# Moving a gelu beside four parts of a feed-forward product, and a chunk's row loads behind the first placements

**Profiler page.** How to read it: one execution, slowest core, us unless ns; L and a number is a source line. 1 busy time by engine, 2 the same in 40 slices (tenths; PEclk the granted TensorE clock), 3 DMA queues, 4 the chain that set the end, 5 groups by cost and what they waited for, 6 DMA issues and landing times.

```text
span 1294.1 us, 21960 instructions
## 1 busy us (share of the span) xinstructions
PE 1147.2 (89%) x7608; PEld 396.1 (31%) x7608; DVE 846.2 (65%) x2940; ACT 701.4 (54%) x948; POOL 419.7 (32%) x414
## 2 busy tenths in 40 slices
PE   4788888989898898998999999899998899899978
PEld 1222222422234222242322224322242224322445
DVE  3666876787777978735787776677764867483112
ACT  8244654466654766675455454555545555556631
POOL 3322210141001401023323222663624755565820
PEclk8566998999998989997799999899998999899988
DMA  4703000300003010001101300013000000000000
GB/s 147 193 27 81 15 2 1 50 26 25 1 1 50 2 50 2 1 2 32 21 2 50 50 1 2 1 35 65 2 1 9 2 1 1 10 1 1 1 9 9
DMA packets 36031, 31.75 MB, mean 25 GB/s; under 512 B 4049, under 2 KB 35409, under 8 KB 35921
## 3 DMA queue, kind: packets, MB, share of 16 engines
q1 hardware_dynamic: 35920, 30.36, 10.3%
HBM read 16.33 MB, written 13.63 MB: 23 GB/s over the span
## 4 chain that ended last, share of the span: by engine, by line
PE 63%; issue 17%; DVE 10%; ACT 7%; DMA 1%; SPq 1%; POOL 1%; DVEq 0%; ACTq 0%; POOLq 0%
PE psum L801 14%; PE psum L783 11%; PE psum L907 8%; PE psum L915 8%; PE psum L765 7%; PE psum L820 6%; DVE above_out L1125 5%; ACT probs L1004 3%; DVE max_parts L1125 2%; PE psum L937 2%; PE psum L890 1%; PE psum L852 1%; PE psum L839 1%; PE psum L880 1%; DMA q_rows<-max_rows 1%
## 5 line engine op out<-in xcount | busy, mean ns | idle before, releaser
L1125 DVE CUSTOM_DVE_ANT_0 above_out<-psum,above 128x512 bf16<-128x512 f32 (+3 forms) x1280 | 721.7, 607 | 321.2 <-PE psum L765 316.1
L1004 ACT ACTIVATE probs<-psum 128x1024 f32<-128x1024 f32 (+3 forms) x746 | 580.9, 794 | 534.0 <-PE psum L783 531.7
L765 PE MATMUL psum<-k_rows,q_rows 48*128 48x512 bf16 (+3 forms) x1280 | 401.5, 375 | 59.8 <-DVE max_parts L1125 46.7
L783 PE MATMUL psum<-q_rows,k_rows 51*128 51x512 bf16 (+3 forms) x1280 | 381.6, 370 | 22.9 <-ACT probs L1004 18.0
L602 POOL TENSOR_SCALAR_AFFINE_SELECT probs<-probs 128x512 f32<-128x512 f32 x128 | 81.7, 638 | 445.9 <-ACT probs L1004 445.9
L783 PEld LDWEIGHTS psum<-q_rows,k_rows 51*128 51x128 bf16 x1280 | 95.0, 94 | 402.0 <-issue 193.4
L616 POOL TENSOR_TENSOR k_rows<-k_rows,probs 128x2048 f32<-128x2048 f32 x36 | 163.3, 4537 | 47.4 <-ACT probs L1004 44.7
L801 PE MATMUL psum<-probs,va_mem 128*32 128x512 f32 (+3 forms) x1280 | 163.4, 585 | 5.2 <-ACT sums L1011 5.2
L801 PE MATMUL psum<-probs,v_b 128*32 128x512 f32 (+3 forms) x1280 | 156.0, 560 | 0.9 <-ACT sums L1011 0.9
L765 PEld LDWEIGHTS psum<-k_rows,q_rows 48*128 48x128 bf16 x1280 | 96.2, 95 | 180.6 <-DVE max_parts L1125 152.2
L1125 DVE DVE_READ_ACCUMULATOR2_ANT max_parts<- 128x1 f32 x1280 | 106.1, 83 | 0.1
(11 more groups left out here) (88 smaller groups left out, 628.8 us busy)
## 6 DMA issues: line engine op xcount, KB each, us to landing
q_rows<-rows_b_q SPq DMA_DIRECT2D x8, 384.0 KB, 6.2
k_rows<-rows_b_k SPq DMA_DIRECT2D x8, 384.0 KB, 9.9
q_rows<-rows_a_q SPq DMA_DIRECT2D x6, 384.0 KB, 6.2
k_rows<-rows_a_k SPq DMA_DIRECT2D x6, 384.0 KB, 9.2
rows_a_q<-hidden SPq DMA_DIRECT2D x4, 384.0 KB, 2.6
rows_a_k<-hidden SPq DMA_DIRECT2D x4, 384.0 KB, 3.3
w_sb<-in_w SPq DMA_DIRECT2D x2, 768.0 KB, 10.8
rows_b_q<-hidden SPq DMA_DIRECT2D x4, 384.0 KB, 2.6
```

Of the source, the lines that this page charges most:

```text
L765: nc.tensor.matmul(bank[RING_BANK[e][0]][:, 0:w], q_rows[rows, (CHUNKS * layer + c) % 2, u, i * P:(i + 1) * P], k_rows[rows, key_slot(laye ...
L783: done = nc.tensor.matmul(bank[score_bank(n, h)][:, 0:w], k_rows[rows, key_slot(layer, kt // TPC), u, kt % TPC * P:(kt % TPC + 1) * P], q_ ...
L1004: nc.scalar.activation(probs[:, n % SLOTS, first:end, 0:w], psum[:, b:b + end - first, 0:w], ACT.Exp, scale=HD ** -0.5 if JOBS[j][0] == 0 ...
L1125: nc.vector.tensor_tensor_reduce(above_out[:, FREED[e] % 2, 0:w], bank[RING_BANK[e][0]][:, 0:w], mask, 1.0, -3e38, ALU.add, ALU.max, max_p ...
```

**Old kernel.**

| | before |
|---|---|
| time, median of 3 (us) | 1292.7 (1292.57 to 1294.63) |
| profiled execution: its time, its span (us) | 1295.84, 1294.1 |
| busy: TensorE, VectorE, ScalarE, GpSimd | 89%, 65%, 54%, 32% |
| chain that ended last | TensorE 63%, issue 17%, VectorE 10%, ScalarE 7% |
| exponentials (L1004), busy us and count | 580.9, 746 |
| second feed-forward products (L915), busy us and count | 101.8, 768 |

**Computes.**

```
x = x + attn_a(layernorm(x))  # 16 heads of width 8, causal softmax, output product
x = x + ffn(layernorm(x))     # relu(x@sw1+sb1)@sw2 + one of two experts picked per token, hidden 512
x = x + attn_b(layernorm(x))  # x + gelu(o)@Wf + bf; q is x itself, values are 512 wide
x = x + ffn(layernorm(x))     # the same weights again
```

**Modification.** The gelu of a chunk of the second attention layer leaves `project_out` and stands within `up_and_down` of the feed-forward chain before it (f = 3, 4 and 5 for the chunks 0, 1 and 2), after four of its eight `down` parts. The other four parts (24 products of 128x128 by 128x128) are put into one slot, the step after the gelu's. The last chunk's gelu stays in the tail. A bound on the start of later chains is left out, and two chain ends move. The norms of the chunks 2 and 3 move from steps -8 and -4 to -4 and -2, and with them the projections that follow by four steps. The second chunk's rows, until now loaded in one go ahead of all placements, are loaded by quads: the first behind the first placement, the other three behind the second.

```diff
-CHAIN_ENDS = [52, 100, 150, 205, 246, 280, 318]
+CHAIN_ENDS = [52, 100, 150, 205, 250, 285, 318]
+
+LAST_DOWNS = 4
...
-        out.append((step, what, i, part))
+        for p in range(part, 2 * TPC) if what == "down" and part == LAST_DOWNS and CHUNKS - 1 <= i < 2 * CHUNKS - 2 else (part,):
+            out.append((step, what, i, p))
         return step
...
     def up_and_down(f):
+
         i = NORMS.index(("f", f))
+        c = f - CHUNKS + 1
         return ([("turn", i, 0, 1), ("gate", f, 0, 1)] + [("up", f, m, 1) for m in range(HCH)]
-                + [("down", f, part, 1) for part in range(2 * TPC)])
+                + [("down", f, part, 1) for part in range(LAST_DOWNS)]
+                + ([("gelu", c, 0, 1), ("down", f, LAST_DOWNS, 1)] if 0 <= c < CHUNKS - 1 else
+                   [("down", f, part, 1) for part in range(LAST_DOWNS, 2 * TPC)]))
...
     def project_out(c):
-        return [("gelu", c, 0, 2)] + [("project", CHUNKS + c, part, 1) for part in range(TPC)]
+        return [("project", CHUNKS + c, part, 1) for part in range(TPC)]
...
-    put(-RAMP, "norm", 2)
-    put(-RAMP + TPC // 2, "norm", 3)
-    t = -RAMP + NORM_STEPS
+    put(-4, "norm", 2)
+    put(-2, "norm", 3)
+    t = -4 + NORM_STEPS
...
     for c in range(1, CHUNKS - 1):
-        t = max(t, FIRST[QUADS * (CHUNKS + c + 1)] + LAG + OUT_LAG[1] + 1)
         t = spread(project_out(c), t, 0)
...
-    for what, i, part, _ in project_out(CHUNKS - 1) + norm("f", 2 * CHUNKS - 1) + up_and_down(2 * CHUNKS - 1):
+    for what, i, part, _ in [("gelu", CHUNKS - 1, 0, 2)] + project_out(CHUNKS - 1) + norm("f", 2 * CHUNKS - 1) + up_and_down(2 * CHUNKS - 1):
         put(TAIL, what, i, part)
...
+        def rows_loaded(layer, c):
+
+            return 64 * (layer + (c > 0) + (QUADS - 1) * (c == 1))
...
             sync_store_rows(sp, 0, 1)
-            sync_load_rows(sp, 0, 1, 0, HEADS // 2)
             for t in STEPS:
                 for j in range(len(JOBS)):
                     if MAX_STEP[j] + TURN_LAG == t:
                         sync_place(sp, j)
+                        for q in {0: (0,), 1: (1, 2, 3)}.get(j, ()):
+                            sync_load_rows(sp, 0, 1, 2 * q, 2 * q + 2)
...
                 elif q == 0:
-                    pe.wait_ge(s[f"rows{c}"], 64 * (layer + (c > 0)))
+                    pe.wait_ge(s[f"rows{c}"], rows_loaded(layer, c))
```

**After the run.** Change in run time: -1.5%.

The changed kernel took 1270.05 us (median of four, 1269.82 to 1272.87) against 1293.66 us (median of four, 1292.57 to 1306.90): the ratio is 0.9848, with a 95% interval of 0.9808 to 0.9887. That is 23.6 us less, inside the forecast range and more than the 14.5 us forecast.

A forecast was written before the change was run, and what follows sets the result against it. TensorE's queue was taken as the bound (63% TensorE, 17% issue time in the chain of waits). Three gelus at 3.5 us (10.5 us) plus 4 us net at the start gave 14.5 us: 1278 us, 8 times in 10 within 1268 to 1288.

The forecast's parts named there:

- ScalarE's detour: At each gelu ScalarE loads a table, runs four activations and reloads the exponential's table; TensorE stands idle for 4.56 us.
- the parts are 3.06 us and leave 1.5 us of the hole: At three gelus, 24 second products put 3.06 us of work from busy steps into the hole, of which 1.5 us stays.
- the clock gives about 0.5 us per gelu: At three gelus, a shorter hole keeping the clock up saves about 1 us each, of which half is counted.
- the first job's row maxima, placed ahead of the second chunk's row loads, let the first score start 5 to 6 us earlier: At the start, earlier placement and fewer statistics before the first maxima bring the first score some 5 to 6 us earlier.
- the projections moved into the steps cost part of it, 4 us net: Third-chunk projections move from the ramp into the steps and cost part of the start's gain back, leaving 4 us net.
- rows of the second chunk might come too late: Three quads of rows miss the second chunk's maxima at step 6, 15 us of waiting: 1297 us; chance of slower 0.07.

**Why the prediction was right, and where its sum was off.**

The main cause of the 23.6 us is the work put beside the gelus. With that part of the change alone the kernel took 1274.61 us against 1292.31 us, 17.7 us less. In the traces of the kernel before and of the change, the stretch with the three gelus (steps 204 to 292) went from 372.0 to 350.0 us. With the rest of the change in place and only the four `down` parts taken back to slots of their own, the stretch took 372.0 us again, and the kernel's time was 0.9975 of the time before (interval 0.9940 to 1.0010).

**That ScalarE's detour (the table of the gelu, four activations, the exponential's table again) leaves TensorE idle, and that work fits there: right.** Before, TensorE waited 4.56, 5.01 and 4.85 us at the three gelus. After, the four parts run while ScalarE loads its tables and takes its four activations, and no score product waits behind them.

**That the parts are 3.06 us and leave 1.5 us of the hole: wrong.** The prediction took a row of 12 instructions (1.53 us) for 12 of the 24 products of the code. Each such float32 product stands as two instructions in the trace, so those 12 were one part of six products; the four parts are 48 instructions and took 5.62 us. So the hole was filled to its end, and TensorE's idle time in the stretch fell by 13.6 us where 3 x 3.06 = 9.2 us was forecast.

**That the clock gives about 0.5 us per gelu: far too small.** Before, TensorE stood idle for 4.5 us at the first gelu; its granted clock, 1.00 ahead of it, was 0.89 on the mean of that hole and 0.50 (its lower level, 1.2 GHz) over the next 5.5 us. After, it stayed at 1.00 (2.4 GHz) through the same place. Windows of before (window, length, busy time of TensorE, its weight loads, VectorE, ScalarE and GpSimd, granted clock, DMA share and GB/s):

```profile
810.00:819.00 9.00, 8.72 (x68) 2.59 (x66) 7.22 (x33) 5.92 (x7) 5.01 (x2) 1.00 0.00 1
819.50:824.00 4.50, 0.01 (x1) 0.00 (x0) 1.06 (x6) 4.46 (x8) 4.42 (x3) 0.89 0.00 0
824.00:829.50 5.50, 5.43 (x23) 2.27 (x25) 1.31 (x4) 2.55 (x4) 5.26 (x6) 0.50 0.00 0
```

Windows of the changed kernel at its first gelu:

```profile
797.10:802.70 5.60, 5.60 (x54) 5.46 (x52) 0.30 (x2) 5.20 (x7) 0.00 (x0) 1.00 0.00 0
802.70:809.00 6.30, 6.02 (x56) 2.14 (x55) 5.66 (x20) 4.87 (x8) 2.71 (x1) 1.00 0.02 4
```

Over the stretch the same 2423 instructions were busy 8.4 us less, 2.8 us per gelu, in this pair of traces. The forecast had looked at one group of eight value products (0.86 us) and a little beside, where the lower clock lasted over scores, maxima and output products as well. That the clock pays by itself was shown by adding work: with 48 instructions whose results nobody reads beside each gelu, and nothing moved, the stretch fell from 372.0 to 365.8 us in one trace, and the old instructions were busy 7.4 us less by difference; over the 6.3 us behind the first gelu the clock was 1.00. The Trainium skill ("TensorE: Matmul & The Clock Gate", "Part 1: The HAM clock gate") says that the clock follows how busy the array has lately been; the trace agrees, since useless products kept it at 1.00 where an idle TensorE came back at 0.50.

The size of this term is not fixed. With the gelu part of the change alone the stretch took 353.0 us, and the same instructions were busy 4.0 us less (335.78 against 339.78 us). There the clock was also low where no hole stood ahead of it: 0.53 over 7 us, while TensorE had been idle for only 1.2 us of the 16 us before. What brought it down is open. Even 4.0 us, 1.3 us per gelu, is more than twice the forecast.

Idle and clock together are 13.6 + 8.4 = 22.0 us in the pair of traces, 15.0 + 4.0 = 19.0 us with the gelu part alone; 10.5 us were forecast for the gelus.

**That the first job's row maxima, placed ahead of the second chunk's row loads, let the first score start 5 to 6 us earlier: right, and under-sized.** It started at 40.98 us instead of 49.49 us, 8.5 us earlier, and no wait for that placement was left.

**That the projections moved into the steps cost part of it, 4 us net: the sign of the net gain is right, its size is not settled, and the cost itself was not measured apart.** On one chip the whole change took 1266.52 us and the gelu part alone 1274.61 us, 8.1 us apart, and none of the six executions of the whole change was as slow as any of the six of the gelu part alone. With the start alone the kernel's time was 0.9975 of the time before, about 3 us less, but the interval (0.9938 to 1.0012) holds no gain at all too. In the seven traces taken, step 72 began 5.8 us earlier on the mean with the new start (four traces) than with the old (three). About 3 to 8 us is what these three estimates give. Two traces alone would have told the wrong story: in the first pair the lead was 0.3 us by step 72, since the trace of before had run steps 28 to 72 at a clock of 0.97 and the six others, old start or new, at 0.89 to 0.92; in the last pair 11.8 us at step 72 had shrunk to 2.5 us by step 204, since the gelu part alone ran the steps between in 446.7 us at 0.97 where the six others took 455.9 to 456.0 us at 0.94.

**That rows of the second chunk might come too late: this did not show.** In the changed kernel TensorE waits for loaded rows once, 6.8 us for the first chunk's ahead of the first maxima, as it did before. The bias load, which had held SyncE's queue for 6.99 us behind all of the second chunk's rows, took 1.07 us behind a quarter of them.

So the time was in the range because the mechanism and the place were right, and because the range was wide enough for a gelu term that was about half of what it measured: a miscount of instructions and a clock term far too small, both on the same side. How much of the start's gain each of its two parts makes (the row loads, the norms) was not tried.

**What to carry to other kernels.**

When one engine's detour starves TensorE, look in the schedule for TensorE work that is ready and depends on nothing of that detour, and put enough of it there to cover the whole hole. Count its length from the trace's instructions, not from the calls in the code. Price such a hole twice: the idle time, and the products behind it at the lower clock; over the three gelus here that was 13.6 and 8.4 us in one pair of traces, 15.0 and 4.0 us in another.

A lead at the start should be judged by many executions, not by one pair of traces, when the stretch behind it runs at a varying clock. Before a difference between two traces is put down to the change, look at the same stretch in every other trace that has it.

**What the runs showed of the hardware that was not expected.**

Adding 144 matrix instructions that nobody needs shortened a stretch from 372.0 to 365.8 us in the one trace taken. The same 907 TensorE instructions of steps 28 to 72 took between 162.5 and 172.4 us in seven traces, at granted clocks of 0.97 to 0.89; two executions of the changed kernel itself took 172.4 and 169.7 us for them. The clock also fell where TensorE had been idle for only 1.2 us of the 16 us before: 0.53 over the next 7 us, 6.98 us of them busy. The load of the biases held SyncE's queue for 6.99 us behind all of the second chunk's rows and for 1.07 us behind a quarter of them.
